# Target attention over history: the matrix engine's loop covers all steps but the last

**Trace summary.** One profiled execution on the slowest core, in us unless ns is written; L12 is line 12 of the kernel. 1 busy time (PEld: TensorE's weight loads), 2 busy tenths in 40 slices (PEclk: granted clock), 3 DMA queues, 4 the chain that ended last, 5 costly groups with the idle time before them and its releaser, 6 DMA issues.

```text
span 592.1 us, 41650 instructions
## 1 busy us (share of the span) xinstructions
PE 542.7 (92%) x18666; PEld 438.5 (74%) x18666; DVE 522.1 (88%) x577; ACT 263.3 (44%) x885; POOL 307.1 (52%) x1125
## 2 busy tenths in 40 slices
PE   5677799999999999999999999999999999999976
PEld 4465678787787877778787787877778787787755
DVE  4747689999999999999999999999999999999950
ACT  2223355445444554455445444553455345544523
POOL 6644445473745638364473745538364563836300
PEclk9879999999999999999999999999999999999999
DMA  8977699999999999999999999999999999999910
GB/s 329 412 272 245 240 403 401 403 397 408 396 402 404 406 394 397 399 404 399 402 402 404 397 392 413 403 395 392 408 399 403 401 404 398 397 405 405 396 73 7
DMA packets 47694, 219.17 MB, mean 370 GB/s; under 512 B 5696, under 2 KB 14416, under 8 KB 47648
## 3 DMA queue, kind: packets, MB, share of 16 engines
q1 hardware_dynamic: 46368, 217.35, 93.3%
q0 software_dynamic: 704, 1.05, 0.5%
q10 hardware_dynamic: 576, 0.25, 0.2%
HBM read 217.58 MB, written 1.05 MB: 369 GB/s over the span
## 4 chain that ended last, share of the span: by engine, by line
PE 72%; ACT 8%; DMA 8%; issue 6%; DVE 5%; SPq 0%; ACTq 0%; POOLq 0%; POOL 0%; DVEq 0%
PE ps_c L278 27%; PE ps_s L247 24%; PE ps_p L261 10%; ACT p_pad L385 8%; DMA hist<-r_history_sequence 7%; PE ps_y L288 4%; PE ps_u L235 3%; PE ps_u L295 3%; DVE blocks L447 3%; DMA w_in<-L_rec_W_o 1%; PE ps_p L337 1%; DVE probs_t L471 1%; DVE weights L467 1%; SPq L151 0%; DVE inv_sum L465 0%
## 5 line engine op out<-in xcount | busy, mean ns | idle before, releaser
L447 DVE STREAM_TRANSPOSE blocks<-hist 128x1536 f32<-128x1536 f32 (+1 forms) x256 | 457.6, 1818 | 13.0 <-DMA hist<-r_history_sequence 12.1
L196 POOL COPY u_pad<-u_sb 32x32 f32<-32x32 f32 x1024 | 234.4, 229 | 193.0 <-ACT u_sb L371 135.1
L278 PE MATMUL ps_c<-hist,p_pad 64*32 64x128 f32 x12800 | 203.2, 272 | 11.8 <-issue 11.0
L247 PE MATMUL ps_s<-blocks,u_pad 128*32 128x200 f32 x4096 | 194.0, 336 | 17.6 <-ACT p_pad L385 8.4
L278 PEld LDWEIGHTS ps_c<-hist,p_pad 64*32 64x32 f32 x12800 | 183.4, 106 | 34.5 <-issue 33.3
L385 ACT ACTIVATE p_pad<-ps_p,own 128x200 f32<-128x200 f32 x512 | 170.1, 443 | 44.3 <-PE ps_p L261 44.3
L247 PEld LDWEIGHTS ps_s<-blocks,u_pad 128*32 128x32 f32 x4096 | 123.6, 110 | 71.1 <-DVE blocks L447 21.2
L394 ACT COPY ctx_sb<-ps_c 128x128 f32<-128x128 f32 x128 | 27.8, 269 | 138.6 <-PE ps_c L278 138.6
L200 POOL TENSOR_SCALAR bias<-mask 128x200 f32<-128x200 int32 x64 | 56.5, 882 | 58.7 <-DVE neg_max L456 43.5
L376 ACT ACTIVATE probs<-neg_score,neg_max 128x200 f32<-128x200 f32 x64 | 29.6, 462 | 121.0 <-DVE neg_max L456 121.0
L261 PE MATMUL ps_p<-probs_t,place_sel 128*64 128x112 f32 x1024 | 64.7, 269 | 8.5 <-DVE probs_t L471 6.0
(11 more groups left out here) (37 smaller groups left out, 84.1 us busy)
## 6 DMA issues: line engine op xcount, KB each, us to landing
hist<-r_history_sequence SPq DMA_DIRECT2D x128, 832.0 KB, 8.5
hist<-r_history_sequence SPq DMA_DIRECT2D x128, 768.0 KB, 5.9
mask<-r_mask SPq DMA_DIRECT2D x64, 100.0 KB, 6.2
out<-out_sb POOLq DMA_DIRECT2D x21, 48.0 KB, 4.8
x_t<-r_target_item SPq DMA_DIRECT2D x1, 976.0 KB, 17.2
w_in<-L_rec_W_k ACTq DMA_DIRECT2D x1, 64.0 KB, 2.0
w_in<-L_rec_W_q SPq DMA_DIRECT2D x1, 64.0 KB, 2.3
w_in<-L_rec_W_v ACTq DMA_DIRECT2D x1, 64.0 KB, 6.7
```

The source lines that it names most:

```text
L196: pool.tensor_copy(to, source[Q * c:Q * c + Q, a]).then_inc(u_pad_ready, 1)
L247: mm = pe.matmul(ps_s[ring][Q * b:Q * b + Q, 0:S].rearrange("p (t j) -> p t j", j=J), u_pad[ring][:, i, b, c, :], blocks[slot][:, :, c, J ...
L278: mm = pe.matmul(ps_c[alpha][at:at + Q, 0:D], p_pad[rows, t + par, i, :], hist[2 * ring + i][rows, t + par, :], start=(t == 0), stop=(t + ...
L447: dve.transpose(blocks[g % BLOCKS][:, t0:t1].rearrange("p t c k -> p (t c k)"), hist[g % SLOTS][:, t0:t1, :].rearrange("p t d -> p (t d)") ...
```

**Starting point.**

| what | before |
|---|---|
| time, median of 3 runs | 593.98 us (592.8 to 595.83) |
| the profiled execution: time, span | 593.87 us, 592.1 us |
| busy: PE, PE weight load, DVE, ACT, POOL | 92%, 74%, 88%, 44%, 52% |
| DMA rate over the span (mean) | 370 GB/s, 219.17 MB |
| chain that ended last, by engine | PE 72%, ACT 8%, DMA 8%, issue 6%, DVE 5% |
| the queued load of the remaining target items (x_t, 976 KB), issue to landing | 17.2 us, issued at 7.64 us |
| granted TensorE clock, 20 to 30 and 30 to 40 us | 0.83, 0.72 |

**Reference program.**

```python
# target (2048,128), history (2048,200,128), mask (2048,200), W_q W_k W_v W_o (128,128), all fp32
q = (target_item @ W_q).reshape(b, H, HD)              # H = 4, HD = 32
k = (history_sequence @ W_k).reshape(b, S, H, HD)
v = (history_sequence @ W_v).reshape(b, S, H, HD)
scores = jnp.einsum('bhd,bshd->bhs', q, k) / SCALE     # SCALE = HD ** 0.5
scores = jnp.where(mask[:, None, :] == 0, NEG, scores)
attn = jax.nn.softmax(scores, axis=-1)
out = jnp.einsum('bhs,bshd->bhd', attn, v).reshape(b, A)
return out @ W_o
```

**Modification.** PE's step 0 and the two steps ahead of the last now run inside the loop (21 iterations of three steps); only the last step is straight code. So that step 0 has the form of the others, an empty context (zeros from a memset) is turned in it, `combine(1)` runs ahead of the scores, and PE waits for the whole of x_t before the loop. The 51 small matmuls ahead of the first scores become a loop of 20 transposes, and a loop of 16 transposes stands between the first scores and the main loop. In ring 2, the scores of the next step are multiplied first, in full, and the old context is turned behind them; both then stand ahead of the context matmuls. The mask of the next step is queued behind all four history loads of a step, not between its halves. In the last step the outputs of the round before are multiplied behind both context halves, and the last 32 rows of the output have their own PSUM and SBUF tile. Waits that became redundant are gone.

```diff
--- before.py
+++ after.py
@@ -32,10 +32,11 @@
     TQ = 7
     BIG = 3e38
     INV_SCALE = float(HD) ** -0.5
-    LOOPS = (NP - 1) // RING - 1
-    IDLE = 51
-    WARM = 12
-    assert D == P and GROUP * J == P and S == T * J and NP == RING * (LOOPS + 1) + 1
+    LOOPS = (NP - 1) // RING
+
+    IDLE = 0
+    WARM = (5, 4, 3)
+    assert D == P and GROUP * J == P and S == T * J and NP == RING * LOOPS + 1
 
 
     history_v = history.rearrange("b (j t) d -> (b j) t d", t=T)
@@ -69,6 +70,7 @@
         ctx_sb = sb("ctx_sb", [P, 2, D])
         ctx_t = sb("ctx_t", [P, H, ROUND])
         out_sb = sb("out_sb", [ROUND, D])
+        last_sb = sb("last_sb", [Q, D])
         x_t = sb("x_t", [P, NR * ROUND])
         u_sb = [sb(f"u_sb{n}", [P, H, ROUND]) for n in range(2)]
         w_in = sb("w_in", [P, 4, P])
@@ -153,8 +155,8 @@
                         ).then_inc(hist_loaded[g % SLOTS][h], 16)
                     if i == 1 and h == 0 and p == 0:
                         load_mask(0)
-                    if i == 1 and h == 0 and p + 1 < NP:
-                        load_mask(p + 1)
+                if p + 1 < NP:
+                    load_mask(p + 1)
                 if p == 1:
                     sp.dma_start(x_t[:, ROUND:B], target_t[:, ROUND:B]).then_inc(rest_loaded, 16)
             sp.wait_ge(out_stored, 16 * NR)
@@ -169,6 +171,7 @@
                 pool.memset(pad[:, :, :, :, :], 0.0).then_inc(u_pad_zero, 1)
             pool.memset(weights[:, :], 0.0).then_inc(weights_zero, 1)
 
+            pool.memset(ctx_sb[:, :, :], 0.0).then_inc(ctx_copied, 2)
             pool.memset(ctx_t[:, :, :], 0.0).then_inc(ctx_t_copied, 1)
             pool.memset(x_t[:, B:NR * ROUND], 0.0).then_inc(x_zero, 1)
             pool.wait_ge(ident_ready, 1)
@@ -220,16 +223,17 @@
                     r = p // RING - 1
                     pool.wait_ge(y_copied, r + 1)
                     pool.dma_start(out[r * ROUND:(r + 1) * ROUND, :], out_sb[:, :]).then_inc(out_stored, 16)
-            for r in range(NR - 2, NR):
-                pool.wait_ge(y_copied, r + 1)
-                pool.dma_start(out[r * ROUND:r * ROUND + rows_of(r), :],
-                               out_sb[0:rows_of(r), :]).then_inc(out_stored, 16)
+            pool.wait_ge(y_copied, NR - 1)
+            pool.dma_start(out[(NR - 2) * ROUND:(NR - 1) * ROUND, :], out_sb[:, :]).then_inc(out_stored, 16)
+            pool.wait_ge(y_copied, NR)
+            pool.dma_start(out[(NR - 1) * ROUND:B, :], last_sb[:, :]).then_inc(out_stored, 16)
 
         @block.tensor
         def _(pe):
             def combine(r):
 
-                wait(pe, u_copied, r)
+                if not isinstance(r, int):
+                    pe.wait_ge(u_copied, r)
                 at = r * ROUND
                 for h in range(H):
                     mm = pe.matmul(ps_u[:, h * ROUND:(h + 1) * ROUND], w_qk[:, h, :],
@@ -255,7 +259,6 @@
             def place(q):
 
                 pe.wait_ge(probs_turned, q + 1)
-                wait(pe, expanded, q)
                 for x in range(4):
                     for alpha in range(2):
                         mm = pe.matmul(
@@ -296,25 +299,34 @@
                                    start=(h == 0), stop=(h == H - 1))
                 mm.then_inc(y_done, 1)
 
-            def step(q, ring, r, first=False):
-
+            def warm(rounds):
+
+                with pe.Fori(0, rounds):
+                    for _ in range(4):
+                        pe.transpose(ps_y[:, 0:P], ident[:, :], ident[:, :])
+
+            def step(q, ring, r):
+
+                after = (ring + 1) % RING
                 place(q)
-                if not first:
-                    pe.wait_ge(ctx_copied, 2 * q)
+                if ring < 2:
+                    pe.wait_ge(ctx_copied, 2 * q + 2)
                     turn_context()
                     if ring == 0:
                         combine(r + 1)
                     if ring == 1:
                         outputs(q - 1)
-                scores(q + 1, (ring + 1) % RING, 0)
-                pe.wait_ge(expanded, q + 1)
-                scores(q + 1, (ring + 1) % RING, 1)
+                    scores(q + 1, after, 0)
+                    pe.wait_ge(expanded, q + 1)
+                    scores(q + 1, after, 1)
+                else:
+                    scores(q + 1, after, 0)
+                    scores(q + 1, after, 1)
+                    pe.wait_ge(expanded, q + 1)
+                    pe.wait_ge(ctx_copied, 2 * q + 2)
+                    turn_context()
                 context(ring, 0)
                 context(ring, 1)
-                if first:
-                    pe.wait_ge(rest_loaded, 16)
-                    pe.wait_ge(x_zero, 1)
-                    combine(1)
 
             of_head = (ps_s[0], ps_s[1], ps_s[2], ps_c[0])
             pe.wait_ge(qk_loaded, 32)
@@ -332,31 +344,37 @@
                           start=True, stop=True).then_inc(w_vo_done, 1)
             pe.wait_ge(w_vo_copied, 4)
             pe.wait_ge(sel_ready, 3)
+            pe.wait_ge(x_zero, 1)
 
             for _ in range(IDLE):
                 pe.matmul(ps_p[0:Q, 0:Q], ident[:, 0:Q], ident[:, 0:Q], start=True, stop=True)
+            warm(WARM[0])
             scores(0, 0, 0)
             scores(0, 0, 1)
-            step(0, 0, 0, first=True)
+            pe.wait_ge(rest_loaded, 16)
+            warm(WARM[1])
             with pe.Fori(0, LOOPS) as r:
+                step(3 * r, 0, r)
                 step(3 * r + 1, 1, r)
                 step(3 * r + 2, 2, r)
-                step(3 * r + 3, 0, r + 1)
-            step(NP - 3, 1, NR - 2)
-            step(NP - 2, 2, NR - 2)
 
             place(NP - 1)
-            pe.wait_ge(ctx_copied, 2 * (NP - 1))
+            pe.wait_ge(ctx_copied, 2 * NP)
             turn_context()
-            for _ in range(WARM):
+            pe.wait_ge(ctx_t_copied, NP - 1)
+            for _ in range(4 * WARM[2]):
                 pe.transpose(ps_s[1][:, 0:P], ident[:, :], ident[:, :])
             pe.wait_ge(expanded, NP)
             context(0, 0)
+            context(0, 1)
             outputs(NP - 1)
-            context(0, 1)
-            pe.wait_ge(ctx_copied, 2 * NP)
+            pe.wait_ge(ctx_copied, 2 * NP + 2)
             turn_context()
-            outputs(NP)
+
+            pe.wait_ge(ctx_t_copied, NP + 1)
+            for h in range(H):
+                mm = pe.matmul(ps_p[0:Q, 0:D], ctx_t[:, h, 0:Q], w_vo[:, h, :], start=(h == 0), stop=(h == H - 1))
+            mm.then_inc(y_done, 1)
 
         @block.scalar
         def _(act):
@@ -389,12 +407,12 @@
 
             def finish(p):
                 act.wait_ge(ctx_done, 2 * p + 2)
-                wait(act, ctx_t_done, p)
+                act.wait_ge(ctx_t_done, p + 1)
                 for alpha in range(2):
                     act.copy(ctx_sb[:, alpha, :], ps_c[alpha][:, 0:D]).then_inc(ctx_copied, 1)
 
             def copy_context(p):
-                act.wait_ge(ctx_t_done, p + 1)
+                act.wait_ge(ctx_t_done, p + 2)
                 act.wait_ge(y_done, p // RING + 1)
                 at = (p % RING) * PAIR
                 act.copy(
@@ -428,10 +446,11 @@
                     copy_combined(r + 1)
                 if q % RING == 1 and r >= 1:
                     store(r - 1)
-            store(NR - 2)
             finish(NP - 1)
             copy_context(NP - 1)
-            store(NR - 1)
+            store(NR - 2)
+            act.wait_ge(y_done, NR + 1)
+            act.copy(last_sb[:, :], ps_p[0:Q, 0:D]).then_inc(y_copied, 1)
 
         @block.vector
         def _(dve):
```

**Estimate beforehand.** The prediction took PE to set the pace at 8.42 us a step, with DMA close behind. Middle, start and end summed as 594 - 6 - 7 - 4 = 577; likeliest 576 us, range 568 to 585.

**After the run.** The kernel now needs 0.78% less time.

| what | before | after |
|---|---|---|
| time, median of 16 runs each | 592.55 us (590.41 to 595.83) | 587.97 us (587.11 to 591.46) |
| ratio | | 0.9922, interval 0.9904 to 0.9941 |
| span of the profiled execution | 592.1 us | 585.7 us |

A forecast was written before the change was run, and what follows sets the result against it.

The forecast's parts named there:

- The turn behind the scores shortens one step of three from 8.42 to 7.5 us, 6 us in all: Middle, one step of three: the moved turn covers ACT's expansion; step 7.5 to 7.6 us, 0.3 per step on average.
- DVE and DMA take much of it back, 8.37 us a step are left: Middle, 59 steps: DVE (8.15 us) and DMA (8.2 to 8.45 us) limit the gain; 8.37 against 8.47 us, 6 us.
- The start gains 7 us: Start: fewer first-pass gaps, earlier exponential of step 1 and steady clock, against a later first placement; net 7 us.
- The end gains 4 to 5 us: End: two steps lose gaps of 2.00, 0.8 and 0.4 us, outputs leave the last step's path (1 us); 4 to 5 us.
- The gap that was forecast for leaving the loop: End: one gap on leaving the loop, subtracted from the end's gain; no size of its own given.
- The strongest way to a slower time: Late first step releases loads later, DMA stays at 402 GB/s and never catches up, first-pass gaps stay: 598 us.

**Why the prediction was wrong in the middle, and right at the ends.**

The kernel became 0.8% faster, from 592.55 to 587.97 us. The cause is the loop: taking only the loop part of the change (step 0 and the last steps but one inside TensorE's loop, warm loops ahead of it) gave 583.6 us, ratio 0.984. The new order in one step of three (the scores first, and the transposition of the old context, the turn, behind them) takes 4 to 6 us of those 10 back: the changed kernel with only that order put back took 582.0 us, ratio 0.985.

**"The turn behind the scores shortens one step of three from 8.42 to 7.5 us, 6 us in all": this step failed, in size and in sign.** The middle of the kernel (steps 4 to 61) became 3.9 us longer. The prediction read the wait ahead of the second half of the scores, put down to ACT's expansion, as 0.8 us that would vanish with it. But those scores need the last of DVE's four transposes of the step as well, and DVE ended it just ahead of ACT. The trace of the kernel before showed it: for the same matmuls of such a step, the row of PE names ACT, and the row of the weight load names DVE.

```profile
339.76 1.18 PEld L247 LDWEIGHTS ps_s<-blocks,u_pad 128*32 128x32 f32 x32 [0.78 <-DVE blocks L447]
339.77 1.56 PE L247 MATMUL ps_s<-blocks,u_pad 128*32 128x200 f32 x32 [0.40 <-ACT p_pad L385]
```

The second row also has the size: PE stood idle 0.40 us ahead of these scores, and 0.29 us ahead of the first half. Even with both waits gone the step could not have lost 0.8 us.

With the wait for ACT moved behind most of these scores and the turn left in front, they started 3.59 us after the placement (the first matmuls of a step), not 3.82: the wait was worth 0.23 us a time. The turn (0.59 us) had been free, as it ran inside the wait. Behind DVE-bound scores and ahead of the context matmuls it is on the path: 0.59 - 0.24 = 0.35 us, and the step went from 8.44 to 8.78 us in the mean. In the kernel before, that order alone cost 8.6 us (602.1 against 593.5, ratio 1.017). The order that keeps the turn in front and only moves the wait took 577.1 us, ratio 0.975; its trace shows only 0.8 us of the 4.9 to the old order, in the middle.

**"DVE and DMA take much of it back, 8.37 us a step are left": the limits were named and then not applied to the step in question.** DVE's own work in a step is 8.19 us, measured where it ran without a wait, and this step waits for DVE's last transpose, so it could not take 7.5. DMA stands next: with 1.7 us a step taken off DVE (most of its fourth transpose left out) the pitch was 8.43 us, DMA moved 403 GB/s, and DVE waited 73 us for history loads. The old order in the changed kernel already ran at 8.44 us a step. The sum should have used the slowest of the three resources for each step, and not an average of PE's savings: from 8.48 to 8.43 us that leaves 3 us over the middle, half of what was forecast.

**"The start gains 7 us": right in kind, 5.5 measured.** The wait for all target items (to 23.95 us) and the warm loop behind it (3.4 us, where 2 were counted) put the first placement at 27.3 us, not at 21.2, close to the 27 that the forecast implied. From there to step 4 it took 40.4 us, not 51.9, so 11.5 us were won, where a net gain of 7 needs 13. PE's gaps without a visible cause fell from 9.8 to 5.7 us, as the forecast had it in kind. Its waits for DVE and ACT in this stretch, 3.5 us, are gone, the longest being 2.1 us ahead of step 1, whose exponential stood behind the late queries in ACT's order. I put the remaining 4 us down to the clock, which is an estimate: before, the granted clock was 0.83 and 0.72 in the third and fourth 10 us, and the placements of steps 0 and 1 took 1.76 and 1.75 us; after, it was 0.83 and 1.00, and they took 0.99. The row of step 1 before, then the fourth 10 us after (busy time by engine, PE clock, DMA share, GB/s):

```profile
37.83 1.75 PE L261 MATMUL ps_p<-probs_t,place_sel 128*64 128x112 f32 x16 [2.13 <-DVE probs_t L471]
```

```profile
30.00:40.00 10.00, 8.53 (x296) 6.84 (x292) 7.18 (x9) 3.83 (x14) 6.95 (x27) 1.00 0.61 216
```

With step 0 as straight code again and the warm loops kept, step 4 began 3.3 us later (71.0 us); no run took the warm loops or the earlier queries away alone, so their shares stay open.

**"The end gains 4 to 5 us": right, 4.9 measured.** Moving the three last looped steps back to straight code, with the loop in its place, took the time from 588.0 to 592.2 us and brought gaps of 0.35 and 1.98 us back, with slower matmuls behind them. The gap that was forecast for leaving the loop did not come: PE has no such gap from step 61 on. The new order of the last step accounts for 1 us (31.0 us from step 61 on without it, 30.0 with it).

**The gaps are code that PE runs for the first time.** In both kernels they stand in the first pass through the loop and in straight code, and PE had none between 100 and 540 us. The instruction queue moved 17 packets before and 9 after, 0.15 MB, which is 16 to 17 KB a packet. The Trainium skill ("Runtime: NRT & Kernel Launch", Instruction fetch mechanics) says that code is fetched in blocks of 16 KiB, 256 instructions, and that TensorE holds 2048. By the packets the trace agrees with the block; no run here shows the 2048. The same section of the Trainium skill says that a taken branch with a target outside a window of two pages forces a fetch. Here the loop of three steps is some 1,700 instructions by a count of the listing, and its 21 iterations showed no further packets and no gaps after the first, so in this loop the returns caused none. In two kernels with straight code ahead of the loop and warm loops as well, returns did bring packets and gaps (737 and 972 us).

**The strongest way to a slower time, as it was told, did not happen.** The late first step did release the loads later (the loads of step 3 were queued from 34.3 us, before from 31.9), but between 60 and 110 us DMA ran at 393 to 406 GB/s, where the kernel before moved 289 and 277 GB/s between 60 and 80 us, and step 4 came earlier all the same.

**The late masks cost nothing.** GpSimd waited for them 105 us in all; with the masks back between the halves of the history loads that wait was 21 us and the time 588.8 us against 588.0, the same within the intervals.

**What to carry to other kernels.**

Before you price the removal of a wait, find what the waiting instruction needs next: the weight load's row beside the matmul's row named the second condition here, and the idle time in the matmul's row was the most that could be won. Work that stands in a wait is free, and moving it behind the waiting instruction puts its full length on the path. Where three resources run within 3% of each other, work out the step as the slowest of them, and price the code at both ends of a loop by the gaps of its first pass.

**What the hardware showed that was not expected.**

- A loop can have its code fetched again: two kernels with nearly the same loop took 737 and 972 us, with 97 and 188 packets on the instruction queue against 9 to 17. In the first every second return to the top had a gap of about 7 us (nine of 19), in the second every return had one, up to 10.9 us; both come to about nine packets for each such return. The begin of the loop in the program does not decide it alone, since the slower of the two had it exactly where the kernel before has it. What does stays open.
- Behind such gaps PE can run at a lower clock. Around one return of the slower kernel (busy time by engine, then PE clock, DMA share, GB/s) the granted clock fell while PE had nothing to run, and was 0.50, the lower level of 1.2 GHz, in the 4 us behind; the placement there took 1.76 us, not 0.99:

```profile
439.00:449.00 10.00, 0.00 (x0) 0.18 (x1) 2.54 (x2) 0.37 (x2) 2.84 (x13) 0.65 0.81 328
449.00:453.00 4.00, 3.59 (x25) 3.31 (x25) 0.00 (x0) 1.79 (x6) 0.00 (x0) 0.50 0.02 4
```

  In the kernel with straight code at the end only, a gap of 1.98 us was followed by a granted clock of 0.70 for some 4 us and a placement of 1.69 us. It is not so behind every gap: the kernel before had one of 2.00 us in the step after (step 61), and the placement behind it took 0.99 us.
